# Index spread by TensorE from one row, bias tables copied by DMAs, small transfers on the other queue, set-up matmuls spread over three iterations

**Profiler page.** The page is one execution under the profiler, slowest core; times in us unless marked ns, Lnnn a source line. Parts: engine busy times, 40 slices in busy tenths (PEclk is TensorE's granted clock), DMA queues, the critical chain, the costliest instruction groups (busy, mean ns, idle before and its releaser), DMA issues.

```text
span 776.6 us, 23571 instructions; the slowest of 8 cores (762.6 to 776.6 us)
## 1 busy us (share of the span) xinstructions
PE 729.4 (94%) x8972; PEld 490.7 (63%) x8972; DVE 568.0 (73%) x1016; ACT 585.5 (75%) x895; POOL 445.6 (57%) x456
## 2 busy tenths in 40 slices
PE   4779999998899999999999999999999999999985
PEld 2357666655566776666666666666667666666652
DVE  1376887787777877878878787777887877687731
ACT  3214788876688887888888888878888887787874
POOL 1153676464476675665766757567567476567530
PEclk9987999998899999999999999999999999999998
DMA  3720001000000000000000000000001001001010
GB/s 75 206 66 14 15 23 27 14 16 14 15 24 24 15 28 15 17 29 15 29 15 15 28 19 28 15 16 28 15 19 43 23 25 42 23 23 43 23 43 24
DMA packets 16464, 23.11 MB, mean 30 GB/s; under 512 B 5143, under 2 KB 15511, under 8 KB 16087
## 3 DMA queue, kind: packets, MB, share of 16 engines
q1 hardware_dynamic: 15923, 21.24, 9.8%
q10 hardware_dynamic: 432, 0.36, 0.1%
HBM read 6.72 MB, written 2.54 MB: 12 GB/s over the span
## 4 chain that ended last, share of the span: by engine, by line
PE 86%; DMA 4%; issue 3%; DVE 3%; SPq 2%; ACT 1%; POOL 1%; DVEq 0%; POOLq 0%; ACTq 0%
PE psum L979 15%; PE psum L966 13%; PE psum L996 9%; PE psum L916 8%; PE psum L1026 5%; PE psum L1009 5%; PE psum L952 5%; PE psum L1043 4%; PE psum L940 4%; PE psum L941 4%; PE psum L1055 4%; PE psum L1034 4%; DMA rsum<-inverse 2%; PE psum L1047 2%; SPq L296 1%
## 5 line engine op out<-in xcount | busy, mean ns | idle before, releaser
L397 POOL TENSOR_TENSOR S<-S,mx 98x588 f32<-98x588 f32 x192 | 227.7, 1187 | 249.3 <-DVE mx L730 249.3
L979 PEld LDWEIGHTS psum<-consts,S 98*113 98x113 f32 x1152 | 139.1, 181 | 66.3 <-issue 65.9
L716 DVE TENSOR_TENSOR S<-psum,bias 98x588 f32<-98x588 f32 x192 | 143.3, 766 | 44.5 <-PE psum L966 44.2
L979 PE MATMUL psum<-consts,S 98*113 98x98 f32 x1152 | 152.4, 269 | 5.0 <-POOL S L397 3.3
L538 ACT ACTIVATE E<-psum 113x588 f32<-113x588 f32 x192 | 124.8, 652 | 34.7 <-PE psum L979 25.2
L730 DVE TENSOR_REDUCE mx<-S 98x12 f32<-98x588 f32 x192 | 145.8, 760 | 3.3
L966 PE MATMUL psum<-Kbd,Qbd 64*98 64x147 f32 x1536 | 120.6, 294 | 4.8 <-issue 4.8
L966 PEld LDWEIGHTS psum<-Kbd,Qbd 64*98 64x98 f32 x1536 | 103.8, 163 | 25.4 <-issue 16.5
L380 POOL TENSOR_TENSOR Kbd<-KT,consts 128x588 f32<-128x588 f32 x96 | 111.4, 1180 | 6.9 <-DVE KT L740 6.9
L781 DVE TENSOR_TENSOR oT<-psum,rsum 96x392 f32<-96x392 f32 x96 | 53.3, 561 | 59.2 <-DMA rsum<-inverse 58.9
L996 PEld LDWEIGHTS psum<-E,V 113*32 113x32 f32 x4608 | 72.0, 110 | 32.3 <-issue 32.3
(11 more groups left out here) (80 smaller groups left out, 918.0 us busy)
## 6 DMA issues: line engine op xcount, KB each, us to landing
rsum<-inverse SPq DMA_DIRECT2D x96, 122.5 KB, 2.2
out<-X SPq DMA_DIRECT2D x32, 73.5 KB, 1.8
X<-in_x SPq DMA_DIRECT2D x2, 686.0 KB, 17.8
weights<-in_weights SPq DMA_DIRECT2D x1, 1278.0 KB, 14.2
idx<-in_L_conv_rel_index SPq DMA_DIRECT2D x1, 1200.5 KB, 9.5
X<-in_x SPq DMA_DIRECT2D x4, 171.5 KB, 11.6
X<-in_x SPq DMA_DIRECT2D x2, 343.0 KB, 11.4
weights<-in_weights SPq DMA_DIRECT2D x1, 639.0 KB, 6.8
```

Of the source, the lines that this page charges most:

```text
L397: pool.tensor_tensor(s, s, m, ALU.subtract).then_inc(sub_done[half][wh], 1)
L716: dve.tensor_tensor(strided(S[:, b, w, 0, 0, 0:1], [[KEYS, 2], [2 * KEYS, 2 * HP], [1, N]]), strided(home(f"scores{half}{wh}")[0:MQ, 0, 0: ...
L979: last = pe.transpose(to[0:M2, n // 4, 128 * (n % 4):128 * (n % 4) + MQ], strided(S[:, j.mod(2), w, h, 0, 0:1], [[1, M2]]), ident[0:MQ, 0:MQ])
```

**Starting point.**

| | before |
|---|---|
| device time, median of 3 (lowest to highest) | 777.33 us (773.05 to 779.99) |
| the profiled execution's own time | 778.49 us |
| its span, slowest core (all cores) | 776.6 us (762.6 to 776.6) |
| TensorE busy | 729.4 us, 94% |
| ScalarE, VectorE, GpSimd busy | 585.5, 568.0, 445.6 us |
| mean granted TensorE clock, slowest core | 0.974 |

**Reference program.**

```python
# for each of the three blocks
win  = window_partition(layer_norm(x, g1, b1))        # rolled by 3 in blocks 1 and 3
q, k, v = heads(win @ qkv_w + qkv_b)
attn = (q * dh ** -0.5) @ k.T + rel_table[rel_index]  # a 49 x 49 bias for each head
attn = attn + shift_mask                              # blocks 1 and 3: -100 or -1e9 across regions
x = x + window_reverse(softmax(attn) @ v @ proj_w + proj_b)
x = x + gelu(layer_norm(x, g2, b2) @ w1 + b1) @ w2 + b2
```

**Modification.** The index of blocks 2 and 3 is loaded as one row of 1 x 2401 (before: broadcast to 128 partitions by the DMA), cast to float by ScalarE in five parts, and spread to 128 partitions by five matmuls with a row of ones; VectorE compares out of PSUM. Bias tables are no longer built by VectorE from a tile `whole`: the plain table of each block goes through DRAM (`gat`) into its first slot, 7 DMAs (1 for block 2) copy it to the others, and VectorE adds the masks in place, 5 additions for each shifted block. The index, the small reads of block 1's table and its bias are issued on ScalarE's queue; the copies of blocks 2 and 3 stay on SyncE's. Spread, gather and fold matmuls are divided over the iterations 1, 2 and 3 instead of 1, 3 and 4; the second fold has no wait for the first bias addition any more. ScalarE scales the weights (before: VectorE), the factor of the queries moves into the constant `imask`, and VectorE's table work of the iterations 12 to 14 is gone, with `mask_bias(2)` at 7.

```diff
-            idx = tmp("idx", [128, N * N], i32)
+            idx = tmp("idx", [1, N * N], i32)
+            index = tmp("index", [1, N * N])
...
-        FOLD, BIASES, GATHER = ((6, 0), (5, 0), (5, 320)), (7, 4, 4), (5, 6, 7)
+        FOLD, BIASES, SPREAD, GATHER = ((3, 0), (6, 0), (6, 320)), (7, 7, 7), (5, 6), (0, 1)
+        KEPT = (3, 6, 7)
...
+        def load_bias(eng, t):
+
+            for r in (0, N):
+                for hh in range(2):
+                    h = HEADS * t + HP * hh
+                    eng.dma_start(bias[r:r + N, BASE[t], hh, 0, :].rearrange("p (h m) -> p h m", m=N),
+                                  gat[h:h + HP].rearrange("h (n m) -> n h m", m=N)).then_inc(bias_in[t], 16)
+
+        def copy_bias(eng, t):
+
+            for k in range(1, 8 if PH[t]["shift"] else 2):
+                at, kk = divmod(k, 2)
+                eng.dma_start(bias[:, BASE[t] + at, :, kk, :], bias[:, BASE[t], :, 0, :]).then_inc(bias_in[t], 16)
...
-            def shift_table():
-
-                table = A["table0"]
-                for j in range(WIN):
-                    of = bass.AP(table.tensor, table.offset + WIN - 1 - j, [[2 * WIN - 1, HEADS * (2 * WIN - 1)], [1, WIN]])
-                    sp.dma_start(bands[j].rearrange("h a b -> (h a) b"), of).then_inc(bands_out, 16)
-
-            def spread_table():
-
-                sp.wait_ge(bands_out, 16 * WIN)
-                for r in (0, N):
-                    for i in range(WIN):
-                        of = bass.AP(bands.tensor, bands.offset + WIN * (WIN - 1 - i),
-                                     [[BAND, WIN], [WIN * (2 * WIN - 1), HEADS], [1, N]])
-                        sp.dma_start(whole[r + WIN * i:r + WIN * (i + 1), 0].rearrange("p k (h m) -> p (k h) m", m=N), of)\
-                          .then_inc(whole_in, 16)
-
             def store_tables():
 
                 sp.wait_ge(gat_done, len(PART))
-                sp.dma_start(gat, gath[:, :]).then_inc(gat_out, 16)
+                sp.dma_start(gat[HEADS:NPH * HEADS], gath[:, :]).then_inc(gat_out, 16)
                 sp.wait_ge(gat_out, 16)
 
-            def load_table(t):
-
-                sp.wait_ge(whole_used, t)
-                for r in (0, N):
-                    for hh in range(2):
-                        h = HEADS * (t - 1) + HP * hh
-                        sp.dma_start(whole[r:r + N, 0, hh, :].rearrange("p (h m) -> p h m", m=N),
-                                     gat[h:h + HP].rearrange("h (n m) -> n h m", m=N)).then_inc(whole_in, 16)
-
             load_x(0, 0)
-            shift_table()
             load_weights(0)
             load_x(0, 1)
-            spread_table()
             load_x(0, 2)
-            index = A[L1 + "rel_index"]
-            if len(index.shape) == 2:
-                index = index.rearrange("a b -> (a b)")
-            sp.dma_start(idx[:, :], index.rearrange("(a n) -> a n", a=1).to_broadcast([128, N * N])).then_inc(idx_in, 16)
             load_weights(1)
             load_x(0, 3)
             for part in range(len(LOAD)):
                 load_x(1, part)
             store_tables()
-            load_table(1)
+            for t in (2, 1):
+                load_bias(sp, t)
+            for t in (2, 1):
+                sp.wait_ge(bias_in[t], 16 * 4)
+                copy_bias(sp, t)
...
-            sweep(iteration, {9: lambda: load_table(2)})
+            sweep(iteration)
...
+            index_of = A[L1 + "rel_index"]
+            if len(index_of.shape) == 2:
+                index_of = index_of.rearrange("a b -> (a b)")
+            act.dma_start(idx[:, :], index_of.rearrange("(a n) -> a n", a=1)).then_inc(idx_in, 16)
             act.dma_start(consts[:, 0:width(CONSTS, EARLY)], A["consts"][:, 0:width(CONSTS, EARLY)]).then_inc(const_in[0], 16)
             act.dma_start(tables[:, :], A["tables"]).then_inc(tables_in, 16)
+            table = A["table0"]
+            for j in range(WIN):
+                of = bass.AP(table.tensor, table.offset + WIN - 1 - j, [[2 * WIN - 1, HEADS * (2 * WIN - 1)], [1, WIN]])
+                act.dma_start(bands[j].rearrange("h a b -> (h a) b"), of).then_inc(bands_out, 16)
             act.dma_start(consts[:, width(CONSTS, EARLY):], A["consts"][:, width(CONSTS, EARLY):]).then_inc(const_in[1], 16)
             act.preload_act_table_set("natural_log_exp_and_others")
-            act.wait_ge(const_in[0], 16)
-            for k in range(2, 4):
-                act.activation(V[:, k].rearrange("p w h i v -> p (w h i) v"),
-                               strided(vpad[:, 0:1], [[0, P * HP * 2], [1, VW]]), ACT.Copy).then_inc(v_lined, 1)
+
+            act.wait_ge(idx_in, 16)
+            for a, n in PART:
+                part = slice(N * a, N * (a + n))
+                act.activation(index[:, part], idx[:, part], ACT.Copy).then_inc(index_done, 1)
+            act.wait_ge(bands_out, 16 * WIN)
+            for i in range(WIN):
+                of = bass.AP(bands.tensor, bands.offset + WIN * (WIN - 1 - i),
+                             [[WIN * (2 * WIN - 1), HEADS], [BAND, WIN], [1, N]])
+                act.dma_start(gat[0:HEADS, WIN * i * N:WIN * (i + 1) * N].rearrange("h (j m) -> h j m", m=N), of)\
+                   .then_inc(spread_out, 16)
+
+            def first_bias():
+                act.wait_ge(spread_out, 16 * WIN)
+                load_bias(act, 0)
+
+            def scale_weights(k):
+
+                act.wait_ge(bias_mm, k + 1)
+                for t in SETS[k]:
+                    ga, ga2 = cols[0:R, t, GA1:GA1 + 1], cols[0:R, t, GA2:GA2 + 1]
+                    for w, gain in ((wq, ga), (wk, ga), (wv, ga), (wab, ga2), (wc, ga2)):
+                        last = act.activation(w[:, t], w[:, t], ACT.Copy, scale=gain)
+                    last.then_inc(scaled, 1)
...
+            def first_weights():
+                scale_weights(0)
+                keep_folded(0)
+                keep_gathered()
+                act.wait_ge(bias_in[0], 16 * 4)
+                copy_bias(act, 0)
+
+            def late_weights():
+                keep_folded(1)
+                scale_weights(1)
...
+                if j.c == 0:
+                    act.wait_ge(bias_added, j.t + 1)
...
-            sweep(iteration, {5: lambda: keep_folded(0), 7: keep_gathered, 8: lambda: keep_folded(1)})
+            sweep(iteration, {5: first_bias, 6: first_weights, 7: late_weights})
...
-            def one_hot():
-
-                dve.wait_ge(idx_in, 16)
-                dve.wait_ge(tables_in, 16)
-                for a, n in PART:
-                    part = slice(N * a, N * (a + n))
-                    dve.tensor_scalar(oh_lo[:, part], idx[:, part], kcol[:, 0:1], None, ALU.is_equal)
-                    dve.tensor_scalar(oh_hi[:, part], idx[:, part], kcol[:, 1:2], None, ALU.is_equal).then_inc(onehot, 1)
-
-            def masked_table(t):
-
-                dve.wait_ge(whole_in, 16 * 2 * WIN + 64 * t)
-                if PH[t]["shift"]:
-                    for kind in range(1, 4):
-                        last = dve.tensor_tensor(
-                            strided(whole[:, kind, 0, 0:1], [[N, HEADS], [1, N]]),
-                            strided(whole[:, 0, 0, 0:1], [[N, HEADS], [1, N]]),
-                            strided(neg[:, t, kind - 1, 0:1], [[0, HEADS], [1, N]]), ALU.add)
-                    chain(last)
-
-            def pair_tables(t, row):
-
-                for edge in range(2 if PH[t]["shift"] else 1):
-                    at = BASE[t] + (2 * row + edge)
-                    for kk in range(2):
-                        last = dve.tensor_copy(bias[:, at, :, kk, :], whole[:, 2 * row + kk * edge, :, :])
+            def one_hot(p):
+
+                a, n = PART[p]
+                part, spread_index = slice(N * a, N * (a + n)), bank[SPREAD[p % 2]][:, 0:N * n]
+                dve.wait_ge(spread_mm, p + 1)
+                dve.tensor_scalar(oh_lo[:, part], spread_index, kcol[:, 0:1], None, ALU.is_equal)
+                dve.tensor_scalar(oh_hi[:, part], spread_index, kcol[:, 1:2], None, ALU.is_equal).then_inc(onehot, 1)
+
+            def mask_bias(t):
+
+                dve.wait_ge(bias_in[t], 16 * (4 + 7))
+                dve.wait_ge(const_in[1], 16)
+                for at, kk, kind in ((1, 1, 0), (2, 0, 1), (2, 1, 1), (3, 0, 1), (3, 1, 2)):
+                    b = strided(bias[:, BASE[t] + at, 0, kk, 0:1], [[2 * WN, 2], [N, HP], [1, N]])
+                    m = strided(regions[:, t // 2, kind, 0:1], [[0, 2], [0, HP], [1, N]])
+                    last = dve.tensor_tensor(b, b, m, ALU.add)
...
+            def late_biases():
+                fold_biases(1)
                 fold_offsets(1)
+                mask_bias(0)
+
+            def late_values():
+                line_values(2)
+                line_values(3)
...
-            LATER = {4: first_tables, 5: late_setup, 6: lambda: masked_table(1), 7: lambda: pair_tables(1, 0), 12: lambda: masked_table(2),
```

(146 more changed lines are left out.)

**Predicted.** The prediction took TensorE (94% busy) to bound the pipelined part, with set-up costing only where TensorE waits or runs it alone. 777.3 - 3 (start) - 12 (iterations 12 to 14) + 1 (iteration 7) = 763 us, range 752 to 772.

**Effect.** The kernel now needs 2.6% more time.

| | before | after |
|---|---|---|
| device time, median of 4 executions each (lowest to highest) | 777.11 us (773.05 to 779.99) | 797.25 us (795.68 to 798.95) |
| ratio to before, 95% interval | | 1.0264 (1.021 to 1.0317): slower |
| span of the profiled execution, slowest core | 776.6 us | 797.1 us |
| spans of all cores | 762.6 to 776.6 us | 789.7 to 797.1 us |

A forecast was written before the change was run, and what follows sets the result against it.

The forecast's parts named there:

- iteration 4 starts at 58 to 64 instead of 64.40: 3 us saved: Start: index load of 9.55 us goes, gather and second fold fill TensorE's waits; estimated saving 3 us.
- The second fold: Start: holds TensorE from 55.32 to 64.40, about 9 us; was to move into time when TensorE waits for data.
- The term of 12 us for iterations 12 to 14: Table building: TensorE's 5.6 us idle behind VectorE's copies and 6.4 us of lower clock all go, 12 us saved.
- The term of 1 us for the five mask additions at iteration 7: Iteration 7: the five mask additions may bring 1 us back.
- The rival that the prediction named: First bias addition 12 us later; iteration 7 additions stall TensorE, drop its clock: 786 us; slower by over 1% given 0.05.

**Why the prediction was right in the middle and wrong at the start.**

**The main cause of the measured outcome is ScalarE's in-order list.** The change put on it a wait for seven small DMAs and the issues of 18 more behind it, ahead of and between the activations that TensorE waits for at the start. ScalarE first took TensorE's result at 30.20 us instead of 7.90 us. When only the wait and the eleven issues next to it were moved to SyncE, the time fell from 797.25 to 783.34 us; when the last seven issues, the copies of the bias table, were moved too, it fell to 773.88 us, a ratio of 0.9951 (0.9926 to 0.9976) to the old kernel run beside it (775.84 us). Against this loss at the start stands a gain of 13 us in the iterations 10 to 14.

**The step that failed** was the start, the term "iteration 4 starts at 58 to 64 instead of 64.40: 3 us saved". The prediction did name the 25 small DMAs that ScalarE issues in order, but gave them no price. Iteration 4's first centering matmul (in the old kernel 2.7 us behind the 64.40 that the prediction counts from) came 30.3 us later than before, 97.39 against 67.14. Four things were missed:

- The small reads were taken to land as fast as before. Before, they were issued ahead of the bulk loads and the last landed 4.20 us after its issue. In the changed kernel SyncE had nothing to wait for and issued all bulk loads in 7 us, and the last read landed 17.57 us after its issue, at 25.03 us. With the bulk loads held back until the reads had landed, and nothing else changed, they landed at 12.7 us and the time was 784.13 us. The Trainium skill says in "DMA: Bandwidth & Descriptors", section "Issuing engines are not separate DMA queues", that DMAs started by different engines run on the same 16 DMA engines and interleave, so that a second issuing engine saves only issue time. The trace agrees: 17.57 us beside the bulk loads against 4.20 us.
- Issue time counts on an engine that computes. Seven copies took ScalarE 5.04 us to issue at 25.05 us and seven others 7.36 us at 60.62 us; TensorE idled 15.35 and 6.35 us behind ScalarE.
- The second fold (the matmuls that fold gains and offsets into the weights of blocks 2 and 3) was to move into time in which TensorE waits. It took 9.3 us of TensorE in both kernels (72.05 to 81.32, before 55.12 to 64.40): TensorE's list came to it only after the wait for ScalarE was over. With the copies of the bias table off ScalarE it took 6.6 us.
- Five more matmuls, which spread the index, were mentioned and not summed. Cutting three of them to one column in the 773.88 us kernel gave 767.82 us, 5 to 6 us less, for 5.2 us of matmuls. The gather matmuls, which took 0.82 us in the old kernel, took 1.63 to 1.79 us each in the new one until 58 us.

**The term of 12 us for iterations 12 to 14 held, on the slowest core.** Measured are 13.3 us between iterations 10 and 14 from one kernel's slowest core to the other's. On the old kernel's other cores these four steps took 62.39 to 70.06 us instead of 71.56, so there was less to gain there. Its mechanism was only half told: the prediction saw that TensorE idled behind VectorE's copies and that its granted clock fell (to 0.71 and 0.77 in two stretches), and took the length of the copies for granted. Four copies took 3.88 us, but one that does not give way to GpSimd takes 0.30 us. With eleven such copies put back into the changed kernel, the time rose from 797.25 to 812.74 us, and on a core where GpSimd gave way to them and they took 0.30 us each, the span was 790.0 us, within the changed kernel's own 789.7 to 797.1 us. On a core where they gave way, they took 1.28 us at the median and the span was 811.6 us. Of the eight cores four had copies of 0.30 us at the median, with spans of 790.0 to 794.8 us, and four copies of 1.28 to 1.29 us, with spans of 801.9 to 811.6 us.

The Trainium skill, in "SBUF — State Buffer", section "Who interferes with whom", says that a VectorE copy in a mode that uses two ports and a GpSimd operation need one shared port pair, that whoever issues first has it for the whole instruction, and that the other is blocked. The durations on the two cores agree that one of the two is held up: copies of 0.30 us and GpSimd at 2.95 us on one, copies of 1.28 us and GpSimd at 2.43 us on the other, against 2.29 us for GpSimd where no copies meet it. Who issues first is not seen: GpSimd's recorded start is the earlier one on both cores, by 0.06 and 0.10 us.

**The term of 1 us for the five mask additions at iteration 7** came out in size, but its cause is not shown. From iteration 6 to 7 the changed kernel took 15.53 us (centering matmuls at 123.21 and 138.74), against 14.40 us before (91.21 and 105.61). The additions took 1.95 us of VectorE, and only 0.22 us of TensorE's time there is a wait for VectorE. Another 0.85 us lie in a group of four matmuls that took 1.72 us instead of 0.87 us, with no wait for VectorE at it. No run left the additions out.

**The rival that the prediction named**, 786 us, got the direction and not the mechanism. It expected the first bias addition 12 us later, through the chain of index, gather and copies, and the old clock drop moved to iteration 7. The first bias addition came 40.4 us later (85.71 against 45.32), with 21.7 us of waits for ScalarE ahead of it, and no clock drop came back at iteration 7 (the granted clock was 1.00 from 120 to 160 us).

**What stays open.** With ScalarE freed of the wait and of the 18 issues behind it, the kernel is still 9.0 us behind the old one at iteration 10 (159.06 against 150.04). Cutting three spread matmuls was worth 5 to 6 us. The other 3 to 4 us were not settled. One candidate is on that kernel's chain of waits and was not tested: its first centering matmul starts at 15.87 us instead of 5.12, since two spread matmuls stand ahead of it, and these wait until 12.33 us for ScalarE, which issues eleven DMAs (until 10.25 us) and loads an activation table (1.28 us) before it casts the index. Open too is why the gather matmuls ran at half the pace there and not in the old kernel: seven matmuls added to fill 11.80 us of TensorE's idle time ahead of them left both their durations and the time (797.55 us) as they were.

**What to carry to other kernels.**

A DMA moved from a queue engine to a computing engine brings its issue time (0.4 to 1.8 us each here) and every wait ahead of it into that engine's in-order list; price both against the first instruction behind them that another engine waits for. When a wait is removed from the engine that issues bulk loads, ask which small, urgent transfers will now share the DMA engines with them. Read a VectorE copy's duration by its least and its median: a factor of four between them (0.30 and 1.28 us) was a collision with GpSimd here, and the same copy was free on other cores.

**What the runs showed of the hardware that was not expected.**

- The same seven small reads of DRAM took 4.20 us from the last issue to landing with little beside them, and 17.57 us beside the bulk loads that SyncE had issued.
- One program, eleven copies, two outcomes: on core 0 of the run with the copies put back they took 0.30 us each and cost nothing, on core 1 they took 1.28 us at the median, and the span was 21.6 us longer (811.6 against 790.0). GpSimd's recorded start was 0.06 us ahead of the first copy's on the one and 0.10 us on the other. The first copies of all eight cores follow this: 0.06 to 0.07 us on the three on which GpSimd gave way to them (0, 2 and 4), 0.10 to 0.14 us on the other five. On core 6 VectorE gave way at the first copies (0.14 us) and GpSimd at the later ones (0.07 us).
- At the start the granted clock in the rows and the pace of the matmuls did not go together. In the changed kernel from 44 to 48 us the row shows 1.00, while the gather matmuls take 1.74 and 1.63 us each:

```profile
44.00:48.00 4.00, 4.00 (x6) 0.66 (x6) 1.36 (x2) 0.00 (x0) 0.00 (x0) 1.00 0.00 0
...
55.00:58.00 3.00, 3.00 (x4) 0.43 (x3) 0.00 (x0) 0.57 (x1) 0.00 (x0) 0.50 0.00 0
```

The same matmuls take the same 1.63 us from 55 to 58 us, where the row shows 0.50, and 0.82 us in the old kernel. For the first 50 us the durations are the better witness.
